# Attention scores on 64 array rows, two key heads in turn, in place of block-diagonal keys

**Trace summary.** One profiled execution on the slowest core, in us unless ns is written; L12 is line 12 of the kernel. 1 busy time (PEld: TensorE's weight loads), 2 busy tenths in 40 slices (PEclk: granted clock), 3 DMA queues, 4 the chain that ended last, 5 costly groups with the idle time before them and its releaser, 6 DMA issues.

```text
span 1166.9 us, 19570 instructions
## 1 busy us (share of the span) xinstructions
PE 1127.1 (97%) x6256; PEld 956.6 (82%) x6256; DVE 680.7 (58%) x1330; ACT 644.2 (55%) x2034; POOL 396.9 (34%) x300
## 2 busy tenths in 40 slices
PE   5679999999999999999999999998999999999998
PEld 2578888888888888888888888887988888888887
DVE  1468777877787778777877787779422222122121
ACT  1368788878887888788878887876311001001000
POOL 1344454545454545454545454535000000000000
PEclk9989999999999999999999999999999999999999
DMA  9935222241224222322231223122244443443442
GB/s 286 268 100 149 100 61 76 58 96 64 74 58 97 60 76 58 90 68 76 58 89 68 76 58 92 47 91 73 95 158 162 162 153 117 162 146 124 162 144 90
DMA packets 54680, 123.84 MB, mean 106 GB/s; under 512 B 9216, under 2 KB 29824, under 8 KB 54528
## 3 DMA queue, kind: packets, MB, share of 16 engines
q1 hardware_dynamic: 53936, 123.39, 34.7%
q10 hardware_dynamic: 720, 0.14, 0.1%
HBM read 89.92 MB, written 33.59 MB: 106 GB/s over the span
## 4 chain that ended last, share of the span: by engine, by line
PE 77%; ACT 10%; DVE 5%; DMA 4%; issue 3%; ACTq 0%; SPq 0%; POOL 0%; DVEq 0%
PE bank L593 21%; PE bank L546 12%; PE bank L545 12%; PE bank L544 12%; PE bank L552 7%; PE bank L565 7%; ACT probs L896 5%; ACT h L843 2%; ACT y_corr L818 2%; PE bank L649 2%; PE bank L650 2%; DMA probs<-w_ada_t 1%; DVE pt_lo L1031 1%; DVE yt L1169 1%; DMA yt<-w_ada_t 1%
## 5 line engine op out<-in xcount | busy, mean ns | idle before, releaser
L544 PE MATMUL bank<-w_hi,h_hi 128*128 128x512 f32 (+1 forms) x576 | 215.1, 373 | 5.4 <-DVE w_lo L1031 5.4
L546 PE MATMUL bank<-w_hi,h_lo 128*128 128x512 f32 (+1 forms) x576 | 217.0, 377 | 0.0
L545 PE MATMUL bank<-w_lo,h_hi 128*128 128x512 f32 (+1 forms) x576 | 216.0, 375 | 0.0
L489 POOL TENSOR_TENSOR probs<-probs,rsum 128x512 f32<-128x512 f32 x128 | 135.3, 1058 | 200.5 <-DVE rsum L1159 200.5
L593 PE MATMUL bank<-w_hi,h_hi 128*128 128x512 f32 x496 | 200.1, 403 | 0.0
L593 PE MATMUL bank<-w_hi,h_lo 128*128 128x512 f32 x496 | 195.4, 394 | 0.0
L593 PE MATMUL bank<-w_lo,h_hi 128*128 128x512 f32 x496 | 194.3, 392 | 0.0
L896 ACT ACTIVATE probs<-bank,negmax 128x128 f32<-128x128 f32 x512 | 181.0, 372 | 8.1 <-DVE negmax L1153 5.8
L818 ACT ACTIVATE h_hi<-h 128x512 fp32r<-128x512 f32 (+1 forms) x80 | 57.4, 718 | 136.4 <-PE bank L546 88.8
L544 PEld LDWEIGHTS bank<-w_hi,h_hi 128*128 128x128 f32 x576 | 109.4, 190 | 26.7 <-DVE w_lo L1031 6.0
L479 POOL TENSOR_TENSOR xt<-xt,stat 128x1024 f32<-128x1024 f32 x32 | 78.6, 2456 | 147.7 <-DMA xt<-x_t 112.0
(11 more groups left out here) (96 smaller groups left out, 2196.3 us busy)
## 6 DMA issues: line engine op xcount, KB each, us to landing
xin<-x_in SPq DMA_DIRECT2D x48, 512.0 KB, 3.3
xt<-x_t SPq DMA_DIRECT2D x32, 512.0 KB, 6.2
y_dram<-yt SPq DMA_DIRECT2D x32, 512.0 KB, 6.8
out<-probs SPq DMA_DIRECT2D x32, 512.0 KB, 3.0
h<-y_dram SPq DMA_DIRECT2D x16, 512.0 KB, 4.7
xt<-y_dram SPq DMA_DIRECT2D x16, 512.0 KB, 5.1
xt<-x_in SPq DMA_DIRECT2D x16, 512.0 KB, 4.4
stat<-stat_dram SPq DMA_DIRECT2D x32, 128.0 KB, 5.3
```

What stands on the lines that cost most here:

```text
L489: pool.tensor_tensor(probs[:, u], probs[:, u], rsum[:, u, :].unsqueeze(2).to_broadcast([P, G, P]), ALU.mult).then_inc(p_ready, 1)
L544: pe.matmul(acc, a_hi, b_hi, start=(n == 0), stop=False)
L545: pe.matmul(acc, a_hi, b_lo, start=False, stop=False)
L546: last = pe.matmul(acc, a_lo, b_hi, start=False, stop=(n == len(pairs) - 1))
```

**Old kernel.**

- Time, median of 3 runs: 1170.82 us (1168.8 to 1171.79)
- Span of the profiled execution: 1166.9 us
- TensorE busy: 1127.1 us (97%)
- TensorE weight loads busy: 956.6 us (82%)
- VectorE busy: 680.7 us (58%)
- ScalarE busy: 644.2 us (55%)
- GpSimd busy: 396.9 us (34%)
- Chain that ended last: TensorE 77%, ScalarE 10%, VectorE 5%, DMA 4%

**Task.**

```python
h = layernorm(x) * (1 + scale) + shift          # scale, shift: cond @ W_ada.T + b_ada
q = rope(h @ Wq.T)                              # 16 heads of 64
c_kv = h @ Wkd.T                                # 256 wide
k, v = rope(c_kv @ Wku.T), c_kv @ Wvu.T         # 4 heads of 64
attn = softmax(q @ k.T / 8)                     # per head, 128 x 128, 4 query heads per key head
out = x + (attn @ v) @ Wo.T
```

**Modification.** The zeroed block-diagonal tiles are dropped, and the keys of a pair keep the layout that the transpose gives: one key head on partitions 0 to 63, the other on 64 to 127. A matmul of the scores takes 64 rows and 128 key columns, and matmuls on the two halves alternate, each half with its own PSUM bank. A unit is now one key head with its four query heads. The scores of a sequence come in two blocks of two units instead of four blocks of one, and the maxima, exponentials and reciprocals of the third and fourth unit stand later in the order.

```diff
-        kt_hi = sb("kt_hi", [P, PAIRS, 2, P], F32R)
-        kt_lo = sb("kt_lo", [P, PAIRS, 2, P], F32R)
+        kt_hi = sb("kt_hi", [P, PAIRS, P], F32R)
+        kt_lo = sb("kt_lo", [P, PAIRS, P], F32R)
...
-            def scores(a, u):
-
-                p, m = divmod(u, UNITS // PAIRS)
-                if m == 0:
-                    pe.wait_ge(qt_split, a.count(QC, p + 1))
-                if u == 0:
+            def scores(a, p):
+
+                pe.wait_ge(qt_split, a.count(QC, p + 1))
+                if p == 0:
                     pe.wait_ge(kt_split, a.count(1, 1))
 
-                wait(pe, exp_done, a.count(UNITS, u - 1))
-                last = None
-                for i in range(2):
-                    acc = ps_s[u % 2][:, i * 2 * P:(i + 1) * 2 * P]
-                    last = three_passes(acc, [((qt_hi[:, p, 2 * m + i, :], qt_lo[:, p, 2 * m + i, :]),
-                                               (kt_hi[:, p].rearrange("p e n -> p (e n)"),
-                                                kt_lo[:, p].rearrange("p e n -> p (e n)")))])
-                last.then_inc(s_done, 1)
+                wait(pe, exp_done, a.count(HK, 2 * p))
+                for j in range(G):
+                    cols = slice(j * P, (j + 1) * P)
+                    for n, (q, k) in enumerate(((qt_hi, kt_hi), (qt_hi, kt_lo), (qt_lo, kt_hi))):
+                        for e in range(2):
+                            rows = slice(e * HD, (e + 1) * HD)
+                            last = pe.matmul(ps_s[e][:, cols], q[rows, p, j, :], k[rows, p, :],
+                                             start=(n == 0), stop=(n == 2))
+                            if j == G - 1 and n == 2:
+                                last.then_inc(s_done, 1)
...
             def prob_transposes(a, g):
-                p, e = divmod(g, 2)
-                if e == 0:
-                    pe.wait_ge(p_ready, a.count(UNITS, 2 * p + 2))
+                pe.wait_ge(p_ready, a.count(HK, g + 1))
 
                 wait(pe, pt_split, a.count(HK, g))
-                transposes(ps_pt, [probs[:, 2 * p + j // 2, 2 * (j % 2) + e, :] for j in range(G)]).then_inc(pt_done, 1)
+                transposes(ps_pt, [probs[:, g, j, :] for j in range(G)]).then_inc(pt_done, 1)
...
                 weighted_values(old, 1)
-                scores(a, 1)
                 q_products(s, 0, [0])
                 prob_transposes(old, 3)
                 latent_transposes(s)
-                scores(a, 2)
                 weighted_values(old, 2)
                 q_products(s, 0, [1])
                 kv(s)
-                scores(a, 3)
+                scores(a, 1)
                 weighted_values(old, 3)
...
             def kt_high(s):
                 act.wait_ge(kt_done, s.count(1, 1))
-                for e in range(2):
-                    part = slice(e * HD, (e + 1) * HD)
-                    last = copy(kt_hi[part, :, e, :], ps_tr[part, 0:KV].rearrange("p (a n) -> p a n", a=PAIRS))
-                last.then_inc(kt_hi_ready, 1)
+                copy(kt_hi[:].rearrange("p a n -> p (a n)"), ps_tr[:, 0:KV]).then_inc(kt_hi_ready, 1)
...
-                wait(act, pt_done, a.count(HK, 2 * (u // 2) + 2 - HK))
+                wait(act, pt_done, a.count(HK, u + 1 - HK))
...
                 correction(old, 2)
-                exps(a, 2)
                 rstd_guess(ahead.next())
...
                 v_hi(s)
+                exps(a, 2)
                 pt_high(a, 0)
...
             def kt_low(s):
                 dve.wait_ge(kt_hi_ready, s.count(1, 1))
-                for e in range(2):
-                    part = slice(e * HD, (e + 1) * HD)
-                    last = subtract(kt_lo[part, :, e, :], ps_tr[part, 0:KV].rearrange("p (a n) -> p a n", a=PAIRS),
-                                    kt_hi[part, :, e, :])
-                last.then_inc(kt_split, 1)
+                subtract(kt_lo[:].rearrange("p a n -> p (a n)"), ps_tr[:, 0:KV],
+                         kt_hi[:].rearrange("p a n -> p (a n)")).then_inc(kt_split, 1)
...
                 statistics(far, 1)
-                maxima(a, 2)
                 ckvt_low(s)
                 sums(a, 0)
                 add_y(old, 2)
                 pt_low(old, 3)
                 sums(a, 1)
                 aggregate(far)
+                maxima(a, 2)
+                add_y(old, 3)
+                k_multiply(s)
                 maxima(a, 3)
-                add_y(old, 3)
-                sums(a, 2)
-                k_multiply(s)
                 deviation(far)
                 pt_low(a, 0)
+                sums(a, 2)
```

More of the change, by code:

```diff
@@ L456, in _ @@
             pool.memset(eps[:], EPS).then_inc(const_ready, 1)
-            for t in (v_high, kt_hi, kt_lo):
-                pool.memset(t[:].bitcast(F32), 0.0).then_inc(const_ready, 1)
+            pool.memset(v_high[:].bitcast(F32), 0.0).then_inc(const_ready, 1)
             pool.wait_ge(const_ready, 1)
@@ L679, in _ @@
                 if n == 0:
-                    pe.wait_ge(const_ready, 6)
+                    pe.wait_ge(const_ready, 4)
                     pe.wait_ge(fold_ready, 1)
@@ L782, in _ @@
             weighted_values(last.prev(), 1)
-            scores(last, 1)
             prob_transposes(last.prev(), 3)
@@ L787, in _ @@
             output_piece(FIRST, 2)
-            scores(last, 2)
             weighted_values(last.prev(), 3)
             output_piece(FIRST, 3)
-            scores(last, 3)
+            scores(last, 1)
             output_piece(FIRST.next(), 0)
@@ L966, in _ @@
                 act.dma_start(dst, src).then_inc(const_loaded, 16)
-            act.wait_ge(const_ready, 6)
+            act.wait_ge(const_ready, 4)
             for n in range(N_ADA):
@@ L1244, in residual @@
                                       ALU.add).then_inc(res_ready, 1)
-            dve.wait_ge(const_ready, 6)
+            dve.wait_ge(const_ready, 4)
             dve.tensor_reduce(fold, ident[:].rearrange("p (g b) -> p b g", b=B), AX_X, ALU.add).then_inc(fold_ready, 1)
```

**Estimate beforehand.** The prediction took TensorE to bound the loop. It added 86 us for score matmuls without overlap to 1171 us and took back 10 us for some overlap and fewer blocks: about 1247 us, range 1140 to 1290 us.

**After the run.** The kernel now needs 3.9% more time.

The changed kernel takes 1215.34 us (median of 4 runs, 1213.83 to 1216.15) against 1170.45 us before: ratio 1.0386, 95% interval 1.037 to 1.0402, 45 us slower.

A forecast was written before the change was run, and what follows sets the result against it.

The forecast's parts named there:

- That TensorE bounds the loop, so that the kernel costs what the score matmuls cost: Loop over the sequences: TensorE, busy 25.98 of 26.00 us, sets the time; score matmuls cost 90 us in 32 sequences.
- That the later maxima and exponentials, on engines with 20% to spare, are hidden: ScalarE and VectorE in the loop, busy 20.33 and 19.86 of 26.00 us: moving a maximum and an exponential later costs nothing.
- That 48 half-size matmuls at 0.115 us each cost 86 us more: Score matmuls without overlap: 5.5 us a sequence instead of 2.8, 2.7 us more, 32 times.
- The rival that a pair costs half the old pitch, 1126 us: Score matmuls: row halves run together, 0.06 us a pair, 45 us earlier; chance of faster by over 0.3%: 0.25.
- The milder form of it: Score matmuls: pairs overlap but wait for one 0.115 us load, 1168 us; chance of within 0.3%: 0.10.
- Entering and leaving the half-row form: Around the score blocks on TensorE: could eat the small gain of the 1168 us case; no size of its own given.

**Why the prediction was right in its sign and wrong in its reason.**

The main cause of the 45 us: the change stacks the first two of four score blocks ahead of the query transposes and the last two behind the key and value projection, and so ScalarE's exponentials, which stand in program order between those transposes and the projection, start late, and with them VectorE's work that TensorE waits for in every step. With that order alone and the old full-row matmuls the kernel took 1209.13 us, 3.1 of the 3.9 per cent. With only the second block moved up it took 1194.0 us; the first exponential started 0.72 us later and the step was 0.70 us longer. With only the third block moved down, which puts its exponentials ahead of a copy that VectorE needs, it took 1182.74 us.

- **That TensorE bounds the loop, so that the kernel costs what the score matmuls cost.** Half true. TensorE was busy 25.98 of 26.00 us before, but in every step it already waited some 0.26 us for the round through ScalarE and VectorE: ahead of the second transposes of softmax weights, starts lay 0.49 us apart where 0.23 us is usual, and the modelled end of the matmul before them hid it. A delay of that round by 0.72 us lengthened the step by 0.70 us, and moving TensorE's work in front of its waits made nothing faster (1219.76 us): the wait turned up elsewhere.
- **That the later maxima and exponentials, on engines with 20% to spare, are hidden.** This step failed, and it is the one that cost: put at nothing, the order cost 3.1 of the 3.9 per cent. A busy share of 78% (20.33 of 26 us) says nothing of an engine's place in a round: behind the query transposes ScalarE works through a copy, a correction, eight exponentials and the latent's high part without a gap, and TensorE's key and value projection waits for the last of them.
- **That 48 half-size matmuls at 0.115 us each cost 86 us more.** The pitch was right and the count was wrong. A half-row matmul alone starts every 0.11 us, but the two halves run at the same time: a pair starts every 0.11 us, and a block takes 1.49 us where full rows took 1.51. The term of 86 us is about 0 in the changed kernel. With the halves one behind the other instead of in turn the block takes 2.44 us and the kernel 1266.73 us. The Trainium skill ("TensorE: Matmul & The Clock Gate", Part 3) says that matmuls on distinct row groups run concurrently; the pairs here agree, one every 0.11 us.
- **The rival that a pair costs half the old pitch, 1126 us.** It fell too: a pair costs 0.11 us, as much as a single half-row matmul, so that the overlap only buys back the halving of the tile. The milder form of it, scores unchanged and something lost by entering and leaving, was right for TensorE's own part; that a weight load is what a pair waits for, as it was put, no run shows.
- **Entering and leaving the half-row form** is most of the rest, by the gaps and not by a run of its own. Between full rows and half rows in the same order the step grows by 0.27 us (24.39 to 24.66) and the loss by 0.8 per cent. The first pair starts 0.53 us after the first of the four transposes ahead of it, against 0.36 us with full rows, and the next operation starts 0.20 us behind the last pair instead of 0.12; with these two gaps the first exponential comes 0.21 us later (3.95 against 3.74). The place where TensorE waits in every step adds some 0.1 us: its transposes start 0.15 us behind the end of VectorE's low part, against 0.06 us with full rows. The changed kernel waits for a second semaphore there, since each unit's softmax weights now have a wait of their own; no run separates this from the half rows. The Trainium skill ("TensorEngine Tiling (Array Packing)", Key Properties) says that changing the tiling mode drains the engine; the traces show added gaps of 0.08 to 0.17 us at the two ends, which fits a drain but does not show one.

The forecast of 1247 us, with a range of 1140 to 1290 us, held the measured time by luck: of its sum the 86 us did not come, and the late exponentials, most of the 45 us that came, had been put at nothing.

**What to carry to other kernels.**

Where several engines are coupled in a step, look for the round (transposes, copies in program order, back to the first engine) and not only for the busiest engine: if its length is that of the busiest engine's work, as here, a block moved ahead of the round's start lengthens the step by about its own length (0.72 us of delay, 0.70 us a step). Look for a wait in the distance of two matmul starts, since a busy share can hide it. Operations that alternate between two outputs finish both at the end: VectorE stood 1.51 us until the changed kernel's first block was done. Here that cost nothing by itself, as the first maxima were still done at 423.75 us and ScalarE came to its exponentials at 424.89. Halving a matmul's rows pays only if two halves side by side take less than one full matmul did; here they took as much.

**What the runs showed of the hardware.**

- A float32r matmul of 64 rows and 128 columns starts every 0.11 us, hardly faster than one of 128 rows and 256 columns (0.12 us), and two on different row halves fit into the same 0.11 us.
- With twelve matmuls of one half ahead of twelve of the other, only three of each overlapped, at the joint, and the block took 2.44 us instead of 1.49: here the partners had to stand close together in program order.
